# Score banks opened by the linear part and the mask, with the pair sums behind them, in a four-layer graph network

## The diff under test

`finish_scores` becomes `begin_scores`: the linear part opens the bank, the mask follows, and the last pair step of a half closes it. It waits for `gl`, the mask and the exponentials that last read the bank. `most` waits for the pair sums (`s_zu`) in place of `s_sc`, which now tells that the linear part and the mask are in. The lists of calls of all four engines are put in another order; no call is added or dropped. The transposing and copying of the second half's probabilities moves from the start of period u+1 to the end of period u.

```diff
@@ -1031,26 +1031,25 @@
                 wait(pe, s_zv, g.count(STEPS, step + 1))
                 wait(pe, s_za, g.count(STEPS, step + 1))
                 wait(pe, s_zp, g.count(STEPS, step + 1))
-                if t == 0:
-                    wait(pe, s_e2, g.count(2, half - 1))
                 for c in range(4):
                     last = mm(E[half][32 * c:32 * c + 32, :], ssum[:, t, :],
                               Z[:, half, t, c::4, :],
-                              start=(t == 0), stop=False, skip_group_check=True)
+                              start=False, stop=(t == 3), skip_group_check=True)
                 last.then_inc(s_zu, 1)
 
-            def finish_scores(g, half):
+            def begin_scores(g, half):
 
                 if not g.there():
                     return
-                if half == 0:
-                    wait(pe, s_mb, g.count(plus=1))
+                wait(pe, s_gl, g.count(plus=1))
+                wait(pe, s_mb, g.count(plus=1))
+                wait(pe, s_e2, g.count(2, half - 1))
                 mm(E[half][:, :].rearrange("p (q j) -> p q j", q=4), slin[:, :, :].rearrange("p m h -> p (m h)"),
-                   bcast(gl[:, g.slot2:g.slot2 + 1, :], [F, 4, N]), start=False, stop=False, skip_group_check=True)
+                   bcast(gl[:, g.slot2:g.slot2 + 1, :], [F, 4, N]), start=True, stop=False, skip_group_check=True)
                 for q in range(4):
                     last = mm(E[half][:, q * N:(q + 1) * N],
                               rows[:, half * 4 + q, :, :].rearrange("p m h -> p (m h)"), maskb[:, g.slot2, :],
-                              start=False, stop=(q == 3), skip_group_check=True)
+                              start=False, stop=False, skip_group_check=True)
                 last.then_inc(s_sc, 1)
 
             def transpose_probs(g, half):
@@ -1169,36 +1168,36 @@
                 last.then_inc(s_at2, 1)
 
             def period(u):
-                transpose_probs(at(u, 5), 1)
                 columns0(u)
+                turn_weights1(u)
+                begin_scores(at(u, 4), 0)
+                pair_sums(u - 1, 4)
+                turn_weights2(u)
+                pair_sums(u - 1, 5)
+                pair_sums(u - 1, 6)
+                turn12(u)
+                begin_scores(at(u, 4), 1)
                 filter_values(u)
-                turn12(u)
+                near3(at(u, 7))
+                project0(at(u, 0))
+                project12(u)
                 pair_sums(u - 1, 7)
-                out1_matrices(u)
-                project0(at(u, 0))
-                finish_scores(at(u, 4), 0)
-                project12(u)
-                near3(at(u, 7))
-                attend2(at(u, 5))
                 pair_sums(u, 0)
                 pair_sums(u, 1)
                 pair_sums(u, 2)
+                columns1(u)
+                out1_matrices(u)
+                attend2(at(u, 5))
                 pair_sums(u, 3)
-                turn_back2(at(u, 5))
+                transpose_probs(at(u, 4), 0)
+                filter_hidden(u)
                 attend0(at(u, 0))
                 row_factors(at(u, 1))
-                finish_scores(at(u, 4), 1)
-                transpose_probs(at(u, 4), 0)
+                output_row(u)
+                turn_back2(at(u, 5))
+                turn0(at(u, -1))
                 attend1(at(u, 1))
-                pair_sums(u, 4)
-                turn_weights2(u)
-                filter_hidden(u)
-                pair_sums(u, 5)
-                turn_weights1(u)
-                pair_sums(u, 6)
-                columns1(u)
-                turn0(at(u, -1))
-                output_row(u)
+                transpose_probs(at(u, 4), 1)
 
             turn_weights0()
             in_main_loop(period)
@@ -1360,31 +1359,31 @@
 
             def period(u):
                 copy_turned0(at(u, 0))
-                copy_probs(at(u, 5), 1)
                 relu_mix1(at(u, 2))
                 tiles(u, 0)
+                copy_turned12(u)
+                tiles(u, 1)
+                copy_near3(at(u, 7))
                 copy_h0(at(u, 0))
-                copy_turned12(u)
+                tiles(u, 2)
+                copy_projected(u)
                 tanh_scores0(at(u, 0))
-                tiles(u, 1)
+                tiles(u, 3)
+                exps(at(u, 4), 0)
                 exp_scores0(at(u, 0))
-                copy_projected(u)
-                filter_radial(u)
-                tiles(u, 2)
-                tiles(u, 3)
-                copy_near3(at(u, 7))
                 tiles(u, 4)
                 copy_attended2(at(u, 5))
+                filter_radial(u)
                 factors1(at(u, 1))
-                exps(at(u, 4), 0)
-                relu_attended2(at(u, 5))
-                tiles(u, 5)
-                filter_softplus(u)
-                tiles(u, 6)
-                copy_nbr1(at(u, 1))
                 copy_probs(at(u, 4), 0)
                 exps(at(u, 4), 1)
+                relu_attended2(at(u, 5))
+                filter_softplus(u)
+                copy_nbr1(at(u, 1))
+                tiles(u, 5)
+                tiles(u, 6)
                 tiles(u, 7)
+                copy_probs(at(u, 4), 1)
 
             in_main_loop(period)
             last_phase_scalar(act)
@@ -1536,7 +1535,7 @@
 
                 if not g.there():
                     return
-                wait(dve, s_sc, g.count(2, half + 1))
+                wait(dve, s_zu, g.count(STEPS, 4 * half + 4))
                 V.tensor_reduce(negmax[:, g.slot2, 4 * half:4 * half + 4],
                                 E[half][:, :].rearrange("p (q j) -> p q j", q=4), X, ALU.max,
                                 negate=True).then_inc(s_mx2, 1)
@@ -1701,45 +1700,45 @@
                                     ALU.subtract, ALU.mult).then_inc(s_x3, 1)
 
             def period(u):
+                check_adj(at(u, 0))
+                leaky1(at(u, 2))
+                tiles(u, 0)
+                add1(at(u, 2))
+                tiles(u, 1)
+                weights1_ready(u)
+                tiles(u, 2)
+                max1(at(u, 1), at(u, LAG))
                 variance2(at(u, 6), u)
-                check_adj(at(u, 0))
-                tiles(u, 0)
-                leaky1(at(u, 2))
-                tiles(u, 1)
-                add1(at(u, 2))
                 most(at(u, 4), 0)
+                tiles(u, 3)
                 stats1(at(u, 2))
-                tiles(u, 2)
+                filter_scaled(u)
+                tiles(u, 4)
+                variance1(at(u, 2), u)
                 score_matrices(u)
-                weights1_ready(u)
-                weights2_scaled(u)
-                tiles(u, 3)
-                filter_scaled(u)
-                max1(at(u, 1), at(u, LAG))
-                tiles(u, 4)
+                filter_bias(u)
+                out1_kept(u)
                 exponents1(at(u, 1))
-                variance1(at(u, 2), u)
-                tiles(u, 5)
-                tiles(u, 6)
-                weights1(at(u, 1))
+                most(at(u, 4), 1)
                 recip0(at(u, 0))
                 add0(at(u, 0))
+                weights1(at(u, 1))
+                stats0(at(u, 0))
+                tiles(u, 5)
+                recip1(at(u, 1))
+                variance0(at(u, 0), u)
+                weights2_ready(u)
+                tiles(u, 6)
+                mixed1(at(u, 1))
+                filter_exponents(u)
                 leaky2(at(u, 5))
-                stats0(at(u, 0))
-                filter_exponents(u)
+                normed_three(u)
                 normed2(at(u, 5))
-                most(at(u, 4), 1)
-                filter_bias(u)
-                variance0(at(u, 0), u)
+                add2(at(u, 5))
+                tiles(u, 7)
+                stats2(at(u, 5))
                 output_row_kept(u)
-                weights2_ready(u)
-                tiles(u, 7)
-                out1_kept(u)
-                recip1(at(u, 1))
-                add2(at(u, 5))
-                stats2(at(u, 5))
-                normed_three(u)
-                mixed1(at(u, 1))
+                weights2_scaled(u)
 
             weights0_ready()
             in_main_loop(period)
@@ -1807,12 +1806,12 @@
                 tiles(u, 2)
                 tiles(u, 3)
                 tiles(u, 4)
+                mask(at(u, LAG))
                 tiles(u, 5)
                 weights0(at(u, 0))
                 tiles(u, 6)
                 tiles(u, 7)
                 shifted_three(u)
-                mask(at(u, LAG))
                 rstd_three(u)
 
             in_main_loop(period)
```

More of the change, by code:

```diff
@@ L303, in build @@
         s_zu = sem("tiles_summed")
-        s_sc = sem("scores_done")
+        s_sc = sem("scores_begun")
         s_mx2 = sem("max2_done")
```

## The program it belongs to

```python
# x: (64, 128, 128), adj: (64, 128, 128) of 0 and 1, float32; layers 0 to 3, each x = _layernorm(x + layer(x, adj))
# layer 0: h = x @ W; attn = softmax(where(adj > 0, tanh(s1_i + s2_j), -1e15)); attn @ h (x itself where a column of adj is empty)
# layer 1: h = x @ W; leaky_relu(softmax(leaky_relu(s_i + s_j)) @ h + adj @ h)
# layer 2, eight heads of 16:
        g_l = (h @ W_l.T).reshape(b, n, H, F)
        g_r = (h @ W_r.T).reshape(b, n, H, F)
        g_sum = g_r[:, :, None, :, :] + g_l[:, None, :, :, :]
        e = jnp.einsum('bijhf,f->bijh', jax.nn.leaky_relu(g_sum, SLOPE), w_attn)
        mask = adj_mat[..., None]
        e = e * mask
        e = jnp.where(mask == 0, -jnp.inf, e)
        a = jax.nn.softmax(e, axis=2)
        attn_res = jnp.einsum('bijh,bjhf->bihf', a, g_r)
        out = jax.nn.leaky_relu(attn_res.reshape(b, n, H * F), SLOPE)
# layer 3: filter W of the distances (here adj), sum_j y_j * W_ij, then two dense layers with softplus between
```

## Baseline

| what | value |
|---|---|
| time, median of 3 runs | 1101.05 us (1100.59 to 1102.15) |
| profiled execution: its time, its span | 1100.45 us, 1098.7 us |
| PE matmul busy | 1042.0 us, 95% of the span |
| DVE busy | 1014.9 us, 92% |
| ACT busy | 1031.3 us, 94% |
| POOL busy | 998.3 us, 91% |
| mean granted clock of PE | 0.988 |

### Its profile

The page is one execution under the profiler, slowest core; times in us unless marked ns, Lnnn a source line. Parts: engine busy times, 40 slices in busy tenths (PEclk is TensorE's granted clock), DMA queues, the critical chain, the costliest instruction groups (busy, mean ns, idle before and its releaser), DMA issues.

```text
span 1098.7 us, 25710 instructions
## 1 busy us (share of the span) xinstructions
PE 1042.0 (95%) x8474; PEld 533.3 (49%) x8474; DVE 1014.9 (92%) x2435; ACT 1031.3 (94%) x2810; POOL 998.3 (91%) x834
## 2 busy tenths in 40 slices
PE   4599999999999999999999999999999999999794
PEld 3445545555455554555545555445554454543352
DVE  4489999999999999999999999999999999998396
ACT  2489999999999999999999999999999999999597
POOL 1399999999999999999999999999999999999475
PEclk9999999999999999999999999999999999999897
DMA  2000000000000000000000000000000000000013
GB/s 51 3 10 11 11 11 7 11 11 11 11 6 12 11 11 10 7 11 10 11 12 6 11 11 11 12 6 11 11 11 11 7 10 9 2 2 1 1 58 97
DMA packets 29807, 14.86 MB, mean 14 GB/s; under 512 B 3927, under 2 KB 29676, under 8 KB 29676
## 3 DMA queue, kind: packets, MB, share of 16 engines
q1 hardware_dynamic: 29676, 13.20, 4.2%
HBM read 9.00 MB, written 4.19 MB: 12 GB/s over the span
## 4 chain that ended last, share of the span: by engine, by line
ACT 66%; issue 17%; PE 3%; DVE 3%; POOL 1%; ACTq 0%; DVEq 0%; POOLq 0%
ACT Z L1248 17%; ACT Z L1246 12%; ACT prob L1257 11%; ACT pT L1266 5%; ACT turned L1274 3%; ACT sT L1346 2%; ACT exp L1301 2%; ACT nbr L1334 2%; ACT gl L1314 1%; ACT gx L1315 1%; ACT x12T L1282 1%; ACT tanh L1294 1%; POOL Z L1770 1%; ACT relu L1352 1%; ACT near L1359 1%
## 5 line engine op out<-in xcount | busy, mean ns | idle before, releaser
L1770 POOL TENSOR_TENSOR Z<-gl,gx 128x896 f32<-128x896 f32 x512 | 845.9, 1684 | 12.1 <-ACT gr L1316 11.5
L1531 DVE TENSOR_TENSOR Z<-bank,gx 128x1024 f32<-128x1024 f32 x512 | 608.0, 1210 | 0.0
L1248 ACT ACTIVATE Z<-Z 128x896 f32<-128x896 f32 x512 | 518.5, 1013 | 4.6 <-POOL Z L1770 4.6
L1037 PE MATMUL bank<-Z,ssum 128*32 128x512 f32 x4096 | 480.7, 597 | 2.7 <-issue 1.8
L1246 ACT ACTIVATE Z<-gl,gr 128x128 f32<-128x128 f32 x512 | 238.8, 466 | 0.0
L1037 PEld LDWEIGHTS bank<-Z,ssum 128*32 128x32 f32 x4096 | 126.0, 111 | 225.9 <-issue 186.2
L1257 ACT ACTIVATE prob<-bank,negmax 128x128 f32<-128x128 f32 x512 | 152.5, 431 | 0.0
L1048 PE MATMUL bank<-gl,slin 128*128 128x512 f32 x256 | 131.4, 595 | 0.0
L1266 ACT ACTIVATE pT<-bank 128x512 f32<-128x512 f32 x128 | 88.0, 687 | 2.0 <-PE bank L1066 2.0
L1540 DVE TENSOR_REDUCE negmax<-bank 128x4 f32<-128x512 f32 x128 | 87.2, 681 | 1.2 <-PE bank L1051 1.2
L1066 PE MATMUL bank<-ident,prob 128*128 128x128 f32 x512 | 77.5, 274 | 2.4 <-ACT prob L1257 2.3
(11 more groups left out here) (192 smaller groups left out, 1714.4 us busy)
## 6 DMA issues: line engine op xcount, KB each, us to landing
xin<-x_dram SPq DMA_DIRECT2D x64, 64.0 KB, 2.0
adj_a<-adj_dram SPq DMA_DIRECT2D x64, 64.0 KB, 1.8
out_dram<-Z SPq DMA_DIRECT2D x16, 256.0 KB, 2.3
vec<-L_gnn_w_attn_dram SPq DMA_DIRECT2D x8, 0.1 KB, 1.6
ident<-ident_dram SPq DMA_DIRECT2D x1, 64.0 KB, 2.0
w0x<-L_gnn_W_dram SPq DMA_DIRECT2D x1, 64.0 KB, 2.0
vec<-L_gnn_a_dram SPq DMA_DIRECT2D x4, 0.5 KB, 2.1
w1x<-L_gnn_W_dram SPq DMA_DIRECT2D x1, 64.0 KB, 1.9
```

The lines of the kernel that those rows point to most:

```text
L1037: last = mm(E[half][32 * c:32 * c + 32, :], ssum[:, t, :], Z[:, half, t, c::4, :], start=(t == 0), stop=False, skip_group_check=True)
L1248: A(Z[:, half, t, last:TILES, :], Z[:, half, t, last:TILES, :], ACT.Relu).then_inc(s_za, 1)
L1531: V.tensor_tensor(Z[:, half, t, 0:count, :], bcast(GL[g.slot2][:, 0:N].rearrange("p (a j) -> p a j", a=1), [F, count, N]), bcast(minus_gr, ...
L1770: G.tensor_tensor(Z[:, half, t, first:TILES, :], bcast(gl[:, g.slot2:g.slot2 + 1, :], [F, TILES - first, N]), bcast(minus_gr, [F, TILES - ...
```

## Timing with the edit

The kernel now needs 2.1% more time.

The changed kernel took 1123.65 us (1123.54 to 1125.19, 4 runs) against 1101.09 us before (1100.59 to 1102.15): 1.0207 times as long, 95% interval 1.0191 to 1.0222. It is slower by 22.6 us.

The account below looks back on a forecast made before the run. The period of 15.23 us was taken as ACT's list plus its waits, with no engine having room; regaining about 0.06 us a period of ACT's hole, 4 us in all, gave 1097 us, range 1081 to 1121.

Parts of the forecast that it names:

- no work is removed and the grouping of the pair sums brings nothing: All matmuls, pair sums, maxima and exponentials stay as many; pair sums keep three unbroken stretches on PE, which gains nothing.
- its hole ahead of the gl copy: ACT idles 0.10 us, perhaps 0.2, before the gl copy, awaiting projections; about 0.06 us a period returns, 4 us in all.
- the closing chain of the second half: Maximum, exponentials and pT copy, 2.5 us ending PE's period; PE waits 0.25 us, 16 us more; slower by over 0.2%: 0.38.
- a floor of 14.85 us a period: POOL's own floor, from its 0.38 us a period; 24 us is the most that all of it could bring.
- fill and drain keep their number of periods: Start and end of the pipeline, ahead of and behind steady state, keep as many periods as before.
- taking the linear part and the mask's matmuls off the way to the maximum helps: On PE, 1.02 us of linear part ahead of the sums and the mask's matmuls leave the path, easing the closing chain.

## Afterwards

### Why the prediction was wrong

**The main cause.** The changed kernel is slower because its new lists close a ring of waits through all four engines: POOL's maximum steps, mask and layer 0 weights; PE's attend0; DVE's reciprocal and sum of layer 0; PE's transposes of the next graph and attend1; ACT's list from the copy of layer 1's neighbour sum (nbr) to the copies of layer 2's projections (gl, gr); and POOL's next step, which needs these. One lap took 15.7 us, where a period was 15.24 us before, and every engine stood idle for 0.4 us or more of it. Moving POOL's mask, 0.30 us long, behind the layer 0 weights takes it out of the stretch that they wait for: the time fell from 1123.65 to 1106.42 us. Putting the layer 1 weights ahead of reciprocal and sum on DVE, and attend1 ahead of the transposes on PE, shortens the ring elsewhere: 1109.92 us. Both left the opening of the banks as it was.

**That no work is removed and the grouping of the pair sums brings nothing: right.** Busy time on PE is 1042.0 us before and 1043.1 us after. The Trainium skill, in "Perfetto Trace Analysis", section "Identifying the Most-Contended Engine", calls the busy share of matmuls a poor measure of how close a kernel is to roofline, because they are pipelined. No run here tests that reason: PE's busy time stayed within 1.1 us while the span grew by 24.6 us, so the share fell from 95% to 93%.

**That ACT gets back a part of its hole ahead of the gl copy, 0.06 us a period, so that the kernel is 4 us faster: this is the step that failed.** The hole did go: the gl copy starts at 514.48 us, within the last record of its engine, and waits for nobody. But a wait of 0.46 us came ahead of the nbr copy, where ACT's list now meets a late operand, and the period grew by 0.47 us where it was to shrink by 0.06 us. The prediction priced one hole by itself. It looked for the wait that would disappear and for one new tight chain, and did not follow the new order of each engine around from one period to the next, which is where the ring is seen.

**That the closing chain of the second half (maximum, exponentials, transposes) could hold PE for 0.25 us a period, 1117 us: right that it is tight, wrong as the cause.** Moving these transposes behind the opening of the next bank left the changed kernel at 1123.14 us. With mask, layer 1 weights, attend1 and turned factors moved as well, the same edit brought 1106.47 down to 1101.93 us (each against 1102.33 and 1101.32 us for the kernel before measured beside it). It was the second bound, at 15.42 us a period, under the ring at 15.71 us. The 1117 us named lies nearly 7 us short of the time, and rests on another mechanism than the one that acted.

**That POOL enters only as a floor of 14.85 us a period: too little.** POOL is the emptiest engine in both kernels. What counts is where an operation stands in its list relative to one that others wait for: taking the mask from ahead of the layer 0 weights gave back 0.29 us a period in the new lists, and putting it there cost 0.12 us (1109.9 against 1102.33 us) in the old ones.

**That fill and drain keep their number of periods, and so cost the same: the drain does, the fill became shorter.** Behind the last reciprocal of layer 0 both kernels take 132 us, but the changed kernel's fill is about 5 us shorter: 0.47 us times 63 periods is 30 us, and that reciprocal came 24.7 us later.

**That taking the linear part and the mask's matmuls off the way to the maximum helps: not seen.** Put into the old lists, with the mask made a period earlier, the opening of the banks took the kernel to 1180.74 us; the linear part and mask matmuls of the second half then stand on PE ahead of the turned factors of layer 1 in place of behind them, and DVE waited 0.9 us a period for those. With mask, layer 1 weights and attend1, turned factors and closing transposes moved, opening and new lists together come out at 1.0003 of the kernel before, with a period 0.09 us longer (15.33 against 15.24 us) and a shorter fill: no gain from a shorter way to the maximum can be seen.

**Open.** What bounds the period at 15.33 us in the last kernel. What the old opening of the banks would take in the new lists. The ring through DVE, PE and ACT that the chain shows for the new opening in the old lists, 16.52 us around, was read but not tested by an edit.

### What to carry to other kernels

In a software pipeline with fixed lists and several nearly full engines, the period can be set by a closed lap of waits through the lists and not by the longest list: here 15.71 us, with no list busy for more than 15.27 us. Walk from each operation to its consumer and along that engine's list until you are back at the start one period later, and add up the durations. The waits view gives such a ring away when its entries chain (A waits for B, B for C, ... for A), each about as often as there are periods, with idle time on every engine. Keep operations that nobody waits for soon out of the stretch ahead of one that another engine waits for, on the emptiest engine too, and expect a second bound close under the first: here the two cures of the ring gave 17.2 and 13.7 us, and both together 15.3 us. A short operation can cost a list more than its own length: taking the 0.30 us mask from between two of POOL's steps brought the work behind it 0.51 us nearer.

### What the runs showed of the hardware

ACT's records overlap by about 0.1 us, and by 0.2 us in places: in the changed kernel nbr starts at 506.02 us, takes 0.28 us, and the next starts at 506.20 us; a rectification that starts at 502.25 us and takes 1.05 us is followed by a record at 503.10 us. The Trainium skill, in "ScalarE: Activation LUTs", section "What ACT_TABLE_LOAD costs", gives about 93 ns of overlap for ACTIVATEs in a row, and the trace agrees for the first pair. For this reason ACT's busy time hides holes shorter than that, and starts are the better measure.

PE's granted clock in the fill differed between profiles of nearly the same lists. With mask, layer 1 weights, attend1 and factors moved, and then with the closing transposes moved too, the windows from 20 to 30 us read (length, PE busy first, clock third from the end):

```profile
20.00:30.00 10.00, 5.30 (x20) 4.25 (x20) 5.54 (x31) 2.73 (x11) 1.47 (x3) 1.00 0.05 13
```

```profile
20.00:30.00 10.00, 5.25 (x20) 4.21 (x20) 5.58 (x31) 2.73 (x11) 1.46 (x3) 0.55 0.05 13
```

From 30 to 40 us it was 1.00 and 0.50. Ahead of 20 us both granted 1.00, with PE busy for 7.2 of 20 us. The second thus ran at the half level (1.2 GHz) for most of 20 to 40 us, with PE busy for 12.1 of these 20 us, and the other engines did the same work in it within 0.04 us. DVE's first maximum step started at 45.02 us in it and at 45.21 us in the first. So the lower clock in the fill cost nothing that can be seen. The four executions of the changed kernel do not speak against this: with mean granted clocks of 0.990, 0.985, 0.978 and 0.976 they took 1125.19, 1123.76, 1123.55 and 1123.54 us, the one with the highest clock longest.
